# Dissolving the stage for nodes without edges of a four-layer graph kernel into its three convolutions

## The chip, the cores and the metric

One core of one Trainium2 chip. The metric is the device time of one execution in microseconds (us); the time before is the median of three runs. Names: TensorE is PE in the profile (its weight loads PEld), VectorE DVE, ScalarE ACT, GpSimd POOL, SyncE SP.

## The reference

A graph of 50000 nodes with 128 features and 50000 edges, sorted by their target `dst`; the sources `src` are random. Four layers follow one another, each ending in a residual addition and a layer norm:

```python
def conv(h, l):                     # layer 0, called three times
    m = mlp(concat([h[dst], h[src] - h[dst]]), phi_w1[l], ...)
    agg = segment_sum(m, dst) / max(deg, 1)
    return mlp(agg, psi_w1[l], ...)
pr = x @ proj_w + proj_b
h = relu(conv(x, 0)) + pr
h = relu(conv(h, 1)) + h
x = layernorm(x + conv(h, 2))
x = layernorm(x + attention(x, src, dst))      # gated skip, layer norm, PReLU
x = layernorm(x + gcn2(x, src, dst, edge_weight))
x = layernorm(x + gcn3(x, src, dst))
```

Since every target of an edge may repeat and many nodes are no target at all, there are two kinds of rows: nodes with edges, whose values come out of segment sums over the sorted edges, and nodes without edges. For the latter the sum is empty, so `conv` gives the same constant vector for all of them, and the layers reduce to work on the node's own row.

## The kernel before, in words

The work is tiled in 98 groups (`GROUPS`) of 512 edges or nodes (`GROUP`), four tiles (`TILES`) of 128. Tables `t.h1`, `t.h2`, `t.x1`, `t.x2s` in HBM have 2*ROWS rows of 128 features: the first half in the order of the edges (only the last or first edge of a target holds a valid row), the second half, from `NODE0`, by node number, for the nodes without edges. A gather by source must know at which row the source's value stands. That number, its place, is kept in `t.place`.

Stages run one after the other, each in a block of its own with all engines in step at its end:

- `constants` (L227) loads weights and makes small products of them.
- `segments` (L364) finds by scans over the sorted targets the degree of each target and the first and last edge of its segment, and writes rows of masks and inverses to HBM. It fills `t.place` for all nodes with NODE0 + node.
- `edge_masks` (L888).
- `node_space` (L572), the node stage. POOL scatters the places of all segments' ends into `t.place`: 56 steps of seven indirect DMAs (L653), each of 128 rows; then it fetches the places of the sources, 42 steps of seven (L670). Beside it, in the same 98 steps and six more, the other engines make the rows of the nodes without edges for h1, h2, x1 and x2s (a projection, transposes, three layer norms, a gate with tanh, gamma and beta, PReLU). In each step POOL raises the variances of three norms (a tile of 12 columns) to the power -0.5 (L643), and DVE waits for it.
- `conv_pass` (L987), three times: the convolutions. Per group POOL issues four indirect DMAs for the source rows (L1075); in the first convolution also four for the target rows from x and one that fetches the last 98 columns of places (L1103). PE transposes the rows (L568), multiplies by w_src and w_own (L1149, L1150), phi_w2 (L1168), psi_w1 (L1134), psi_w2 (L1157) and, in the first, proj_w (L1160). ACT evicts with bias and relu, DVE scans the segments (L1279 for the sums, L1248 to carry a target's own column along its segment) and divides by the count (L1284). The third ends in residual and layer norm. Second goes backward over the groups.
- `attention_pass`, and `gcn_pass` four times.

The order of the instructions is written out by hand: every engine has a function `step(i, u)` that holds, for a group g = i - lag, the pieces of work of that engine, in the order of its queue; `run_steps` (L75) peels the first steps, loops over the rest and adds a tail for the lags. Engines wait for each other with semaphores that count groups. Every engine executes its queue in order, so a wait holds up all that stands behind it. In a convolution PE is at step i for group i, ACT and DVE at the same step, and POOL gathers up to three groups ahead (it waits for `turned`, the transposes of group g - 4).

```python
def live(i, lag):
    if isinstance(i, int) and not 0 <= i - lag < GROUPS:
        return None
    return i - lag
```

## Time and profile before

| | |
|---|---|
| median of 3 runs | 9394.54 us (9392.67 to 9396.32) |
| the profiled execution | 9391.69 us, span 9389.7 us |
| mean granted clock share of TensorE | 0.793 |
| busy: PE, DVE, ACT, POOL | 7707.5, 6266.7, 4198.3, 5860.0 us |
| indirect DMAs issued by POOL before the attention stage | L653 x392, L670 x294, L1075 x1568, L1103 x98 |
| moved by DMA | 1273.63 MB, mean 136 GB/s |

How to read the profile: the trace gives each instruction's start and duration on its engine; a group of the lines' view has the instruction's line, engine and operation, its output and inputs, how often it ran, its busy time and the mean duration of one, and the idle time of the engine just before it with what ended it ("issue": the engine waited for nothing that the profile shows). Busy shares are of the whole span; here the stages have different bounds, so the windows' view, cut at the stages' borders, says more.

### The profile page before, as it was taken

Reading aid. Unit: us, or ns where it says so; the run is one execution under the profiler, and the core shown is the slowest. Engines: PE = TensorE matmul, PEld = TensorE weight load, DVE = VectorE, ACT = ScalarE, POOL = GpSimd, SP = SyncE. Lnnn points to the kernel's source line nnn. Section 1 sums busy time; section 2 is a strip of 40 time slices with the busy share of each in tenths; the row PEclk is TensorE's granted clock in tenths of the full one; section 3 lists DMA queues with packets and bytes.
Section 4 is the critical chain, followed back from the end, with each engine's and each line's share of the span. In section 5 each row is a group of like instructions: output and inputs, shape, how many; then the busy total and the mean of one; then the engine's idle time right before and its main releaser. Section 6 shows DMA issues by size and latency. Waiting matters only on the chain. (4 is left out here: it accounts for less than half of the span.)

```text
span 9389.7 us, 143164 instructions
## 1 busy us (share of the span) xinstructions
PE 7707.5 (82%) x26311; PEld 4179.4 (45%) x26311; DVE 6266.7 (67%) x18740; ACT 4198.3 (45%) x8828; POOL 5860.0 (62%) x6603
## 2 busy tenths in 40 slices
PE   4555567999989999999899999979987779975554
PEld 3445553444444444444566666644432225542222
DVE  5777772222244445666799999978988878875555
ACT  3666664444434444555444454445543335530000
POOL 4877777777744444444455555548866546657777
PEclk7666668999999999999867776769985559985555
DMA  3333334555545554555222222227777768863332
GB/s 84 96 93 99 102 97 120 146 146 146 146 141 153 151 151 139 152 153 154 82 74 77 74 76 75 73 76 225 231 203 187 185 176 269 270 208 103 105 103 85
DMA packets 1505118, 1273.63 MB, mean 136 GB/s; under 512 B 318039, under 2 KB 1216596, under 8 KB 1504988
## 3 DMA queue, kind: packets, MB, share of 16 engines
q1 hardware_dynamic: 1349164, 1034.55, 36.4%
q0 software_dynamic: 150528, 236.27, 11.0%
q10 hardware_dynamic: 5296, 1.42, 0.1%
q8 instruction: 39, 0.64, 0.0%
q14 instruction: 91, 0.75, 0.0%
HBM read 751.78 MB, written 529.56 MB: 136 GB/s over the span
## 5 line engine op out<-in xcount | busy, mean ns | idle before, releaser
L1075 POOL DMA_INDIRECT conv_src_rows<-t_h,conv_at_src x784 | 806.7, 1029 | 305.9 <-issue 190.0
L1580 ACT ACTIVATE gcn_y<-bank 64x512 f32<-64x512 f32 (+1 forms) x392 | 232.7, 594 | 1369.5 <-PE bank L1517 1369.5
L713 PE MATMUL bank<-wskip,node_x1T 128*128 128x128 f32 x784 | 303.8, 491 | 523.3 <-ACT node_x1T L743 523.3
L1212 ACT ACTIVATE conv_phi<-bank,phi_b 128x512 f32<-128x512 f32 x588 | 404.0, 687 | 656.1 <-PE bank L1150 656.1
L1268 DVE SCALAR_TENSOR_TENSOR conv_hT<-bank,proj_b,conv_convT 128x512 f32<-128x512 f32 x98 | 73.6, 751 | 846.2 <-ACT conv_convT L1226 846.2
L1502 PE MATMUL bank<-ident,gcn_summed 128*128 128x128 f32 (+1 forms) x1568 | 338.0, 356 | 360.9 <-DVE gcn_summed L1622 353.8
L1149 PE MATMUL bank<-conv_srcT,w_src 128*128 128x512 f32 x1176 | 607.7, 599 | 5.2 <-ACT conv_srcT L1187 3.9
L1150 PE MATMUL bank<-conv_ownT,w_own 128*128 128x512 f32 x1176 | 604.4, 596 | 0.0
L1517 PE MATMUL bank<-gcn_degree,l_row 1*64 1x512 f32 (+1 forms) x784 | 589.6, 841 | 0.0
L1516 PE MATMUL bank<-gcn_agg,gcn_w 128*128 128x512 f32 (+2 forms) x784 | 581.0, 833 | 0.0
L653 POOL DMA_INDIRECT t_place<-node_stage,node_stage_row x392 | 468.2, 1194 | 155.6 <-issue 107.1
L1134 PE MATMUL bank<-conv_mean,psi_w 128*128 128x512 f32 x1176 | 555.1, 594 | 2.6 <-ACT conv_convT L1226 2.6
L1157 PE MATMUL bank<-conv_psi,psi_w 128*128 128x512 f32 x1176 | 553.2, 593 | 2.0 <-ACT conv_psi L1197 2.0
L1168 PE MATMUL bank<-conv_phi,phi_w 128*128 128x512 f32 x1176 | 553.7, 593 | 0.0
L1279 DVE TENSOR_TENSOR_SCAN conv_total<-conv_mask,conv_total,bank 128x512 f32<-128x512 bf16 x291 | 372.4, 1280 | 267.0 <-PE bank L1168 259.1
L1489 PE MATMUL bank<-ident,gcn_y 64*128 64x64 f32 (+1 forms) x1568 | 276.0, 314 | 308.9 <-DVE gcn_res L1670 212.6
L1794 POOL DMA_INDIRECT att_src_rows<-t_x,att_at_src x392 | 445.9, 1137 | 108.9 <-issue 105.9
L1698 DVE TENSOR_TENSOR_SCAN gcn_agg<-gcn_mask,gcn_agg,bank 128x512 f32<-128x512 bf16 (+1 forms) x388 | 494.3, 1274 | 9.2 <-PE bank L1502 4.3
L1649 DVE TENSOR_SCALAR gcn_rows<-gcn_res,gcn_ln_scale,gcn_ln_shift 128x128 f32<-128x128 f32 x784 | 220.9, 355 | 409.7 <-DMA out<-gcn_rows,gcn_at_out 381.2
L1443 POOL DMA_INDIRECT gcn_src_rows<-t_x2s,gcn_at_src x392 | 423.4, 1080 | 112.7 <-issue 102.3
L1489 PEld LDWEIGHTS bank<-ident,gcn_y 64*128 64x128 f32 (+1 forms) x1568 | 196.9, 177 | 622.3 <-issue 571.5
L1443 POOL DMA_INDIRECT gcn_src_rows<-t_y1s,gcn_at_src x392 | 381.7, 974 | 146.6 <-issue 95.5
(327 smaller groups left out, 20863.5 us busy)
## 6 DMA issues: line engine op xcount, KB each, us to landing
conv_inv<-inv_count SPq DMA_DIRECT2D x294, 256.0 KB
t_h<-node_h_rows SPq DMA_DIRECT2D x196, 256.0 KB
t_h<-conv_rows SPq DMA_DIRECT2D x196, 256.0 KB, 3.3
gcn_mask<-same_next SPq DMA_DIRECT2D x392, 128.0 KB
gcn_res_rows<-t_x SPq DMA_DIRECT2D x196, 256.0 KB, 2.9
node_x_rows<-x SPq DMA_DIRECT2D x98, 256.0 KB, 3.4
t_x<-node_x_rows SPq DMA_DIRECT2D x98, 256.0 KB
t_x2s<-node_x_rows SPq DMA_DIRECT2D x98, 256.0 KB
```

The costliest lines, as they stand in the source:

```text
L653: pool.indirect_dma_start(t.place[:, :], bass.IndirectOffsetOnAxis(ap=stage_row[s][:, j:j + 1], axis=0), stage[s][:, j, :], None, bounds_c ...
L1075: pool.indirect_dma_start(rows_[:, j * D:(j + 1) * D], None, table[:, :], bass.IndirectOffsetOnAxis(ap=index[:, j:j + 1], axis=0))\
L1134: pe.matmul(b_psi[h][:, :], c.psi_w1[l][:, h * P:(h + 1) * P], mean[s][:, :], start=True, stop=True).then_inc(S["psi_hid"], 1)
L1149: pe.matmul(b_phi[h][:, :], c.w_src[l][:, h * P:(h + 1) * P], srcT[s][:, :], start=True, stop=False)
L1150: pe.matmul(b_phi[h][:, :], c.w_own[l][:, h * P:(h + 1) * P], ownT[u][:, :], start=False, stop=True).then_inc(S["phi_hid"], 1)
L1157: last = pe.matmul(b_conv[:, :], c.psi_w2[l][:, h, :], psi[s][h][:, :], start=(h == 0), stop=(h == HALVES - 1))
L1168: last = pe.matmul(b_msg[:, :], c.phi_w2[l][:, h, :], phi[s][h][:, :], start=(h == 0), stop=(h == HALVES - 1))
L1443: pool.indirect_dma_start(src_rows[s][:, j * wide:(j + 1) * wide], None, table[:, :], bass.IndirectOffsetOnAxis(ap=at_src[u8][:, j:j + 1], ...
L1489: last = pe.transpose(b_rows[:, j * out_wide:(j + 1) * out_wide], y[s][0:out_wide, j * P:(j + 1) * P], c.ident[0:out_wide, 0:out_wide])
L1516: pe.matmul(b_product[0:out_wide, :], c.gcn_w[n][:, :], agg[s][0:wide, :], start=True, stop=False)
L1517: pe.matmul(b_product[0:out_wide, :], bias_row, degree[m][0:1, :], start=False, stop=True)\
L1698: dve.tensor_tensor_scan(agg[s][0:wide, flow], mask[u][0:wide, flow], b_agg[0:wide, flow], 0.0 if begin else agg[1 - s][0:wide, entry], AL ...
```

## The change

`node_space` is gone. Places are made in a new stage `places`, and the rows of the nodes without edges are made in the convolutions.

- `places`: a histogram of the targets on TensorE. Node n is split into low = n & 127 and high = n >> 7; for each of the 392 columns of edges DVE makes a one-hot tile of low (128x128, bf16) and of high (128x392, bf16), and the product of the two, summed in one bank over all 392, is the number of edges of every node. Sums over partitions (a product with a triangle of ones and one with ones) and a scan give the number of edges ahead of every node; since the edges are sorted, its place follows. One DMA writes `t.place`, now two numbers per row.
- The places of the sources are all fetched in the convolutions: two of each group's four columns in the first, the other two in the second (`FETCHED`), three groups ahead there.
- The first convolution also makes, per group, h1, h2 and x1 of 512 nodes: a projection of x read as columns (a second copy of the input, `x_columns`), four transposes, an addition for h2, and an own layer norm with a root on ACT.
- The second and third make x2s of 49 groups each, one group of nodes for every two steps (`run_lane_steps`, "lane"): transposes, skip and gate as products of whole columns, tanh, two layer norms, PReLU. Their roots, and the third convolution's own, are now a power on POOL in each step (12 columns), one step behind; the gamma and beta operations of the lane are on POOL too (`affine`).
- `segments` no longer computes the ends and starts of segments.

```diff
+def run_lane_steps(eng, step, slots, peeled, tail, left=0):
+    def lane_of(i):
+        def lane(lag):
+            m = i - lag
+            return m // 2 if m % 2 == 0 and 0 <= m // 2 < LANE_GROUPS else None
+        return lane
...
-def node_space(nc, a, c, e, t, bank):
...
+def places(nc, a, c, e, t, bank):
+    BATCHES = COLS // COUNT_BATCH
...
+            @block.tensor
+            def _(pe):
+                for b in range(BATCHES):
+                    pe.wait_ge(S["one_hot"], b + 1)
+                    for j in range(COUNT_BATCH):
+                        last = pe.matmul(b_count[:, 0:COLS], low_hot[b % 4][:, j, :], high_hot[b % 4][:, j, :],
+                                         start=(b == 0 and j == 0), stop=(b == BATCHES - 1 and j == COUNT_BATCH - 1))
+                    last.then_inc(S["counted"], 1)
+                pe.wait_ge(S["copied"], 1)
+                pe.wait_ge(S["filled"], 1)
+                pe.matmul(b_upto[:, 0:COLS], upto[:, :], count[:, :], start=True, stop=True)
+                pe.matmul(b_column[:, 0:COLS], c.ones[:, :], count[:, :], start=True, stop=True).then_inc(S["summed"], 1)
...
+                for b in range(BATCHES):
+                    if b >= 4:
+                        dve.wait_ge(S["counted"], b - 3)
+                    for j in range(COUNT_BATCH):
+                        at = slice(b * COUNT_BATCH + j, b * COUNT_BATCH + j + 1)
+                        dve.tensor_scalar(low_hot[b % 4][:, j, :], low_line[:, :], low[:, at], None, ALU.is_equal)
+                        last = dve.tensor_scalar(high_hot[b % 4][:, j, :], high_line[:, :], high[:, at], None, ALU.is_equal)
+                    last.then_inc(S["one_hot"], 1)
...
 conv_pass, SyncE
+                        if first_layer:
+                            wait_alone(sp, S["passed"], T["projected"], g - 3)
+                            sp.dma_start(n_columns[s][:, :], columns_of(a["x_columns"], g)).then_inc(T["columns_in"][s], 16)
+                            wait_alone(sp, S["passed"], T["centred"], g - 3)
+                            sp.dma_start(tiles(n_rows[s][:, :]), node_rows(a["x"], 0, g)).then_inc(T["rows_in"][s], 16)
...
 conv_pass, GpSimd
+                    if not first_layer and (not isinstance(i, int) or i >= 4):
+                        wait_alone(pool, S["passed"], S["spread"], i - 3)
+                        pool.tensor_tensor(root[u % 2][:, :, :], spread[u % 2][:, :, :], power[:, :, :], ALU.pow)\
+                            .then_inc(S["root"], 1)
...
                         gather(src_rows[s], at_src[u8], src_table, S["gathered"], s)
                         if first_layer:
                             gather(own_rows[s], at_own[u8], a["x"], S["own_in"], s)
-                            wait_alone(pool, S["passed"], S["place_read"], g - 3)
-                            pool.indirect_dma_start(place[s][:, 0, :], None, t.place[:, :],
-                                                    bass.IndirectOffsetOnAxis(ap=at_place[u8][:, 0:1], axis=0))\
-                                .then_inc(S["place_in"][s], 16)
+                            fetch(g, s, u8)
+                        if l == 1 and (not isinstance(g, int) or g + fetch_ahead < GROUPS):
+                            fetch(g + fetch_ahead, (u + fetch_ahead) % 4, (u8 + fetch_ahead) % 8)
+                    m = lane(13)
+                    if m is not None and not first_layer:
+                        s = ((u - 13) % 4) // 2
+                        affine(pool, T, c, m, n_normed, n_gam, n_aff[s])
...
 conv_pass, TensorE
+                        g = live(i, 1)
+                        if g is not None:
+                            s = (u - 1) % 4
+                            pe.wait_ge(T["columns_in"][s], landed(g, s, 4, 16))
+                            wait_from(pe, T["hT"], g)
+                            pe.matmul(b_own[:, :], c.proj_w[:, :], n_columns[s][:, :], start=True, stop=True)\
+                              .then_inc(T["projected"], 1)
+                        g = live(i, 2)
+                        if g is not None:
+                            pe.wait_ge(T["hT"], g + 1)
+                            wait_from(pe, T["h1_rows"], g)
+                            transpose_tiles(pe, b_src, n_hT[u % 2], c).then_inc(T["turned"], 1)
+                    else:
+                        m = lane(3)
...
+                            transpose_tiles(pe, b_own, n_rows[s], c).then_inc(T["turned"], 1)
+                        m = lane(5)
...
+                            transpose_tiles(pe, b_src, n_mixedT, c).then_inc(T["mix_turned"], 1)
+                        m = lane(4)
...
+                            pe.matmul(b_src[:, :], c.wskip[:, :], n_xT[:, :], start=True, stop=True)
+                            pe.matmul(b_own[:, :], c.gate_wide[:, :], n_xT[:, :], start=True, stop=True).then_inc(T["logit"], 1)
...
 conv_pass, VectorE
+                def lane_gate(i, u, lane):
+                    here, there = spread[u % 2], root[(u - 1) % 2]
+                    last = None
+                    if isinstance(i, int) and i == 0:
+                        dve.wait_ge(S["filled"], 1)
+                    else:
+                        wait_alone(dve, S["passed"], S["root"], i)
...
```

## Rows read from the trace of the kernel before

**Rows 1.** Stages: node stage, three convolutions; columns start:end, length, busy per engine, PEclk, DMA
```profile
91.00:1449.00 1358.00, 786.21 (x3332) 656.61 (x3332) 959.67 (x4020) 852.29 (x1961) 1051.32 (x990) 0.65 0.35 96
1449.00:2609.00 1160.00, 1072.41 (x3309) 520.15 (x3310) 265.30 (x292) 474.73 (x778) 890.81 (x1274) 0.99 0.50 143
2609.00:3594.00 985.00, 942.61 (x2776) 454.76 (x2774) 458.00 (x504) 444.63 (x693) 408.65 (x495) 0.98 0.49 146
3594.00:4547.00 953.00, 932.63 (x2744) 450.06 (x2744) 623.68 (x1666) 544.63 (x1079) 435.91 (x489) 0.99 0.54 148
```

**Rows 2.** Timeline at the two borders of the node stage: start, us
```profile
91.13 0.16 POOL L636 MEMSET node_spread<- 128x12 f32 x2 [56.87 <-POOLq L217]
...
1448.92 0.36 SPq L1032 DMA_DIRECT2D conv_mask<-same_prev  x1
```

**Rows 3.** Lines of POOL in the first convolution, 1700:2500
```profile
L1075 POOL DMA_INDIRECT conv_own_rows<-x,conv_at_own x276 | 260.4, 944 | 84.1 <-issue 84.1
...
L1103 POOL DMA_INDIRECT conv_place<-t_place,conv_at_place x69 | 65.1, 944 | 21.0 <-issue 21.0
```

**Rows 4.** Timeline of PE at full clock, one step of the first convolution
```profile
2559.92 0.60 PE L568 MATMUL bank<-ident,conv_src_rows 128*128 128x128 f32 x4
2560.35 1.88 PE L1134 MATMUL bank<-conv_mean,psi_w 128*128 128x512 f32 x4
2562.07 0.60 PE L568 MATMUL bank<-ident,conv_hT 128*128 128x128 f32 x4
```

**Rows 5.** Lines of PE and of POOL in the second convolution, 2700:3500
```profile
L1134 PE MATMUL bank<-conv_mean,psi_w 128*128 128x512 f32 x340 | 160.0, 593 | 0.0
...
L1075 POOL DMA_INDIRECT conv_src_rows<-t_h,conv_at_src x338 | 329.8, 976 | 132.7 <-issue 82.5 <-POOL conv_at_src L1083 50.2
L1083 POOL COPY conv_at_src<-e_src_at_end 128x4 int32 x85 | 15.6, 184 | 322.6 <-PE bank L568 322.6
```

**Rows 6.** Lines of POOL in the third convolution, 3700:4400
```profile
L1075 POOL DMA_INDIRECT conv_src_rows<-t_h,conv_at_src x296 | 320.8, 1084 | 116.7 <-issue 73.0 <-POOL conv_at_src L1083 43.7
```

**Rows 7.** Lines of the whole span: pieces that move into the convolutions
```profile
L653 POOL DMA_INDIRECT t_place<-node_stage,node_stage_row x392 | 468.2, 1194 | 155.6 <-issue 107.1 <-POOL node_stage L650 48.4
...
L643 POOL TENSOR_TENSOR node_root<-node_spread,node_power 128x12 f32<-128x12 f32 x104 | 241.9, 2326 | 20.4 <-DVE node_spread L543 18.9
...
L560 ACT ACTIVATE node_x_rows<-node_xc,node_ln_shift,node_ln_scale 128x128 f32<-128x128 f32 x392 | 161.4, 482 | 47.2 <-DVE node_ln_shift L553 25.0 <-DVE node_res L882 17.4
...
L864 POOL TENSOR_TENSOR att_aff<-att_gam,beta_row 128x512 f32<-128x512 f32 x98 | 152.4, 1555 | 10.6 <-POOL att_gam L859 4.5
...
L859 POOL TENSOR_TENSOR att_gam<-att_normed,gamma_row 128x512 f32<-128x512 f32 x98 | 126.6, 1291 | 291.8 <-ACT att_normed L560 291.8
...
L540 DVE BATCH_NORM_AGGREGATE node_ln_moments<-node_ln_stats 128x2 f32<-128x6 f32 x1176 | 111.6, 157 | 39.0 <-DVE node_ln_stats L536 22.2
...
L536 DVE BATCH_NORM_STATS2 node_ln_stats<-node_xc 128x6 f32<-128x128 f32 x392 | 85.5, 281 | 3.3
...
L882 DVE SCALAR_TENSOR_TENSOR node_res<-node_neg,minus_prelu,node_pos 128x512 f32<-128x512 f32 x98 | 73.7, 752 | 3.5
...
L878 DVE SCALAR_TENSOR_TENSOR node_pos<-node_aff,node_x_rows 128x512 f32<-128x512 f32 x98 | 67.2, 686 | 0.0
```

**Rows 8.** Timeline of DVE: single-source operations, f32 and bf16
```profile
22.59 0.48 DVE L322 TENSOR_SCALAR hid_wide<-ones,hid_empty 128x128 f32<-128x128 f32 x2
...
42.31 0.36 DVE L463 TENSOR_SCALAR seg_row<-seg_last 128x392 bf16<-128x392 f32 x1
42.58 0.36 DVE L464 TENSOR_SCALAR seg_elsewhere<-seg_last 128x392 f32<-128x392 f32 x1
```

**Rows 9.** Timeline of PE at half clock, start of the third convolution
```profile
3604.75 1.91 PE L1150 MATMUL bank<-conv_ownT,w_own 128*128 128x512 f32 x2
```

**Rows 10.** Timeline of POOL in the last steps of the node stage
```profile
1434.33 2.27 POOL L643 TENSOR_TENSOR node_root<-node_spread,node_power 128x12 f32<-128x12 f32 x1 [2.93 <-DVE node_spread L543]
1439.24 2.27 POOL L643 TENSOR_TENSOR node_root<-node_spread,node_power 128x12 f32<-128x12 f32 x1 [2.65 <-DVE node_spread L543]
```

More of the change, by code:

```diff
@@ L83, in run_steps, with lane @@
         step(i, i % slots)
+def run_lane_steps(eng, step, slots, peeled, tail, left=0):
[4 more added lines that the diff above has]
+        return lane
+    for i in range(peeled):
+        step(i, i % slots, lane_of(i))
+    with eng.Fori(peeled // slots, GROUPS // slots - left) as k:
+        for s in range(slots):
+            def lane(lag, s=s):
+                return None if (s - lag) % 2 else k * (slots // 2) + (s - lag) // 2
+            step(slots * k + s, s, lane)
+    for i in range((GROUPS // slots - left) * slots, GROUPS + tail):
+        step(i, i % slots, lane_of(i))
 def live(i, lag):
@@ L463, in _ @@
                 dve.tensor_scalar(row16[2][:, :], last[:, :], FAR, None, ALU.mult)
-                dve.tensor_scalar(elsewhere[:, :], last[:, :], -float(NOWHERE), float(NOWHERE), ALU.mult, ALU.add)
-                link(dve.tensor_tensor(data[0][2][:, :], first[:, :], pos[:, :], ALU.mult))
-                dve.tensor_tensor(e.place_row[:, :], elsewhere[:, :], dst[1][:, :], ALU.add)
                 for d in range(2):
@@ L509, in _ @@
                 dve.tensor_tensor(rdeg[:, :, :], kept[:, :, :], below[:, :, :], ALU.add)
[L510 to L517 removed]
+                dve.reciprocal(inv_count[:, :], count[:, :]).then_inc(S["computed"], 1)
 class LayerNorm:
@@ new lines, in places @@
+        low, high, scaled, node, one, before = (sb(n, [P, COLS]) for n in ("low", "high", "scaled", "node", "one", "before"))
+        src_high = sb("src_high", [P, COLS])
+        upto = sb("upto", [P, P])
+        low_hot = [sb(f"low_hot{s}", [P, COUNT_BATCH, P], BF16) for s in range(4)]
+        high_hot = [sb(f"high_hot{s}", [P, COUNT_BATCH, COLS], BF16) for s in range(4)]
+        count, running, ahead, through, gap, empty, moved, extra = (
+            sb(n, [P, COLS]) for n in ("count", "running", "ahead", "through", "gap", "empty", "moved", "extra"))
@@ L1023, in _, with step @@
             def _(sp):
-                def step(i, u):
+                def step(i, u, lane):
                     g = live(i, 0)
@@ L1113, in _, with step @@
             def _(pe):
-                def step(i, u):
+                def step(i, u, lane):
                     g = live(i, 0)
@@ L1287, in step @@
                         s = (u - 5) % 2
[L1288 to L1295 removed]
+                        wait_alone(dve, S["passed"], S["rows"], g - 1)
@@ new lines, in lane_gate @@
+                    g = live(i, 4)
+                    if g is not None and last_layer:
+                        s = u
+                        dve.wait_ge(S["x_in"][s], landed(g, s, 4, 16))
+                        dve.wait_ge(S["h_turned"], g + 1)
+                        wait_from(dve, S["rows"], g - 3)
+                        dve.tensor_tensor(res[s][:, :], b_rows[:, :], x_rows[s][:, :], ALU.add).then_inc(S["residual"], 1)
+                        dve.wait_ge(S["residual"], g + 1)
+                        last = layernorm_stats(dve, S, S["stats"], S["moments"], g, res[s], ln[s % 2], here[:, 0, :])
@@ L1298, in gcn_pass @@
+                    if last is None:
+                        last = dve.memset(here[:, 0, :], 1.0)
+                    last.then_inc(S["spread"], 1)
+                run_lane_steps(dve, step, 4, 16, 5 if first_layer else 12)
 def gcn_pass(nc, c, e, r, t, bank, n, table, out_table, out):
```

790 lines of the change are left out of this document (414 added, 376 removed).

## The prediction, made before the change was run

> **What bounds the kernel now.** I first cut the span into its stages [rows 1]. The node stage runs from 91.1 to 1448.9 us [rows 2]: 1357.8 us, a seventh of the span, in which no engine is full: POOL is busy for 1051 us, DVE for 960, and TensorE, at a mean clock share of 0.65, for 786. What holds it together is POOL, which issues 392 scatters and 294 fetches and raises 104 tiles to a power. The three convolutions are different. In the first, POOL's lines show nine indirect DMAs per group of 512 edges, each 0.944 us with 0.30 us of "issue" behind it, and no other wait worth naming: 69 groups in 800 us, 11.6 us each [rows 3]. TensorE is busy for 1072 of 1160 us there, close behind. In the second and third TensorE is the bound: 943 of 985 and 933 of 953 us at the full clock [rows 1]. Step by step, four transposes take 0.43 us of its time and four 128x512 instructions 1.72 [rows 4]; a step of the second convolution is twenty such instructions and eight transposes, 9.43 us, and 340 instructions of L1134 in 800 us are 85 steps of 9.41 [rows 5]. POOL, by contrast, sits idle for 322.6 of those 800 us waiting for TensorE's transposes [rows 5]: 3.8 us a group. So the change takes work out of a stage that nothing covers and puts it into three stages, of which one has no free POOL, and two have no free TensorE.
>
> **The change, part by part.**
>
> Removed: the node stage, −1357.8 us. With it go all 392 scatters; the fetches of places do not go, they all move into the first two convolutions. In the segment stage some twenty DVE operations of 0.36 us and more [rows 8] go: −8, an estimate.
>
> Added, the stage of places. For each of 392 columns DVE makes two one-hot tiles (128x128 and 128x392, bf16 in and out, scalar from a pointer) and TensorE one bf16 matmul of 392 columns. DVE: a 128x392 operation with an immediate starts 0.27 us after its neighbour [rows 8]; a pointer costs 0.066 us (752 against 686 ns for the same tile with and without one, L882 and L878) [rows 7]. So at that rate the wide tile is 0.34, the narrow one some 0.20, and the pair 0.54: 212 us for 392, the upper end. If 16-bit tiles on both sides cost no time per element, only a fixed 0.13 each, it is 102, the lower end. TensorE: four f32 instructions of 512 columns take 1.72 us [rows 4], two at half clock 1.71 of spacing (their span is 1.91) [rows 9]. One instruction of 392 columns at half clock is so at most 0.65 us; if a bf16 product needs half the passes of such an instruction, 0.33, and 0.07 for its weights makes 0.40. No row has a bf16 matmul. Both engines are likely near 0.40 per column, so I take 155 us, nearest to TensorE's half rate; ends 102 and 255. The Trainium skill (VectorE: DVE Perf Modes, section "The perf-mode tier table") has bf16 `tensor_scalar` at four elements a cycle against two in f32; by that the pair would be 0.39 and the loop 151 us, and by the f32 rate 212. Around the loop: 5 us of stage border, 6 for the iotas, masks and casts, 8 for the chain of eleven 128x392 operations, 5 for the store and its wait. Sum 179.
>
> First convolution: POOL issues ten indirect DMAs instead of nine, +1.25 us (0.944+0.30) [rows 3]. On TensorE one projection (two instructions, 0.86) and four transposes (0.43) are added: 10.75 becomes 12.0 us, still below POOL's. DVE gains an addition to h1, one to x, four statistics and their sums, some 3.0 us, on 2.7 per group (265 over 98); ACT gains a bias, a copy, a root and four applications, some 3.1, on 4.8 [rows 1, 7]: both below half or two thirds of the step. SP issues ten DMAs a step instead of five, at 0.36 us each [rows 2], which fits. But the same indirect DMA costs 0.944 us here, 0.976 in the second convolution and 1.084 in the third, where DVE has a group's statistics to do [rows 3, 5, 6], and 1.194 in the node stage [rows 7]. The new statistics bring that into the first: ten times 0.07 is my middle, 0 and 0.25 the ends. The Trainium skill (SBUF — State Buffer, section "SBUF: two separate sides") says that VectorE and GpSimd share a port pair under an exclusive lock and that a VectorE operation with two ports keeps GpSimd from writing its descriptors; if the four statistics (0.87 us) held POOL for their whole length, the step would grow by 0.87 rather than 0.7. I take 11.65 → 13.6 us: +191 us for 98 groups.
>
> Second convolution: POOL's step becomes six indirect DMAs of 1.25 (7.5), three small copies and their waits (0.7), the power of 12 columns, 2.33 [rows 7] and 0.15 to the next, and half of an affine pair, (1.291+1.555+0.1)/2 = 1.47 [rows 7]: 12.15 us. With 0.11 more per indirect, as in the third convolution now, 12.8. TensorE's step becomes 9.43 + half of (eight transposes 0.86, four 512-column instructions 1.72) = 10.7. DVE 4.7+3.2 and ACT 4.5+3.2 are below. POOL is the bound: 3.8 us of idleness are used up and 3.4 are added. +3.4×98 = +330. The new waits stand in DVE's queue: it asks for POOL's power in each step before it makes factors and statistics, and behind that wait lies its next scan, which TensorE needs. The power is asked for one step after the spread is ready, and 4.7 us of own scan and mean lie between on DVE, so 2.33 us are hidden; cost 0. ScalarE's negative part waits for POOL's affine pair, which POOL issues at the end of every second step, and queued behind it is the next copy of srcT, which TensorE's hidden product needs; TensorE has 2.1 us to spare per step, so this too costs 0 while POOL sets the pace.
>
> Third convolution: no fetches. POOL: 5.0 + 0.3 + 2.5 + 1.5 + contention 0.5 = 9.8. TensorE 10.75. DVE 6.4+3.2 = 9.6, ACT 5.6+3.2 = 8.8 [rows 1, 7] (per pair of groups DVE adds 0.75+0.69+0.69, two norms of 1.42 and their factors; ACT two norms of 1.65, four copies, a tanh, a relu). With three engines within 1.2 us of each other and waits in both directions I take 11.0: +1.54×98 = +151.
>
> Ends of the second and third: the lane of node rows runs on for about eight steps after the last group; such drained steps took 4.9 us in the node stage [rows 10]. +40 each. In the drain nothing else runs, so this lies on the path. Attention and after: unchanged.
>
> Sum, against the profiled run (span 9389.7, run 9391.7): 9391.7 − 1357.8 − 8 + 179 + 191 + 330 + 40 + 151 + 40 = 8957.9. The median of the runs is 2.8 above that run, so 8961; I say **8960 us**, 4.6% less.
>
> **The rivals.**
> *Lockstep.* The root wait, with DVE at 9.6 and ACT at 8.8 of 10.7 us, does not hide: a late spread delays POOL's power, that delays DVE's scan, that TensorE's product. For it: in-order queues, and the affine pair on POOL falls in every second step only, which makes POOL's odd steps of the third convolution 11.2 us. Against it: 4.7 us of slack on DVE. Price: half of the power per step, 1.2 us, in both later convolutions, 235 us: about 9190; half of that, 9080, is as likely.
> *Cheap.* Contention stays away (DVE's new operations in the first two read one or two tiles as those that cost 0.976 do), and the third runs at TensorE's 10.75: −69 −64 −25, and −40 in the histogram: about 8770.
> *Clock.* TensorE's clock share is 0.98 to 0.99 in the convolutions and 0.65 in the node stage, where it waits for half of the time [rows 1]. In the second convolution it would now wait 2.1 of 12.8 us. At half clock its step is 21.4 us, but then it waits for nothing; in a mix of half and half 16 us a step, +3.2×98: about 9270. Against it: in the first convolution it waited for 1 us of each step and stayed at 0.99.
> *Slower than before.* One mechanism: VectorE's work starves POOL's issue. Sixteen indirect DMAs per group stand on the path in the first two convolutions, so each 0.1 us on all of them costs 157 us. From 8960 the old time is reached at +0.28 us each, a mean of about 1.3 us. The dearest row, 1.194 beside a DVE busy for 71% [rows 7, 1], gives +0.18 over my values in the first and +0.14 in the second: +250, 9210. At 1.35 us it would be about 9430, slower. Nothing in the rows goes so far.
> *It does not do what it says:* places need the fetches all the same, but the fetches that move are 294 of 686 and the scatters vanish; I see no room for no change.
>
> **How the numbers follow.** Forecast 0.58, lockstep 0.20, cheap 0.13, clock 0.04, slower 0.04, elsewhere 0.01 near no change. The forecast's own range by the bounds (histogram −53 to +100, first convolution −69 to +176, second −64 to +100) is 8830 to 9120. The range of 8 in 10 takes in most of lockstep and half of cheap: 8780 to 9170. A measurement of this kernel can tell 0.2% (19 us) from no change. Faster 0.95, within 0.2% 0.01, slower 0.04.
>
> **What would show it.** Between the masks and the first convolution a stage of about 180 us, with DVE and TensorE alternating; its loop tells the price of a bf16 pair. Steps (98 copies of L1187's successor over the stage): 13.6, 12.8 and 11.0 us. POOL without waits in the first two, TensorE without waits in the third. The indirect DMA at 1.0 to 1.1 us in all. If POOL waits for DVE's spread in the second, or DVE for the power, lockstep holds; if the mean of an indirect exceeds 1.2, contention; if the clock share falls below 0.9, the clock. I am wrong if the three stages together add less than 550 us or more than 950.

## The result, and the profile after

| | before | after |
|---|---|---|
| median of 4 runs each | 9395.4 us | 9246.7 us (9236.4 to 9262.8) |
| the profiled execution, its span | 9391.7, 9389.7 us | 9245.0, 9243.3 us |
| mean granted clock share of TensorE | 0.793 | 0.82 |

The ratio is 0.9844, with a 95% interval of 0.9828 to 0.9859: faster by 1.6%, where 4.6% was forecast. The change gained 149 us, not 435, and the result lies 77 us above the range.

First the windows' view of the kernel after, cut at the first instruction of each stage: the places, then the three convolutions. The columns are those of [rows 1].

```profile
83.80:256.60 172.80, 107.10 (x396) 42.23 (x396) 164.52 (x808) 0.00 (x0) 1.68 (x5) 0.77 0.01 3
256.60:1662.60 1406.00, 1214.96 (x3928) 603.26 (x3928) 543.91 (x1480) 762.01 (x1470) 1071.12 (x1372) 0.98 0.68 211
1662.60:2976.50 1313.90, 1109.02 (x3332) 544.07 (x3332) 718.39 (x1773) 719.22 (x1324) 1065.92 (x1092) 0.94 0.47 137
2976.50:4402.20 1425.70, 1127.19 (x3332) 544.75 (x3332) 971.41 (x2801) 822.46 (x1617) 851.29 (x701) 0.94 0.45 126
```

One correction to the reading of before: [rows 1] cut the stages at round numbers, and at 2609 the first convolution was still in its last steps, so that their 15 us and the short stage of edge scalars behind them were counted with the second. Cut at the same kind of instruction (POOL's first copy of the second convolution at 2635.7, SP's first load of the third at 3590.1), the convolutions took 1186.8 (with the edge scalars), 954.4 and 956.8 us before. So they grew by 219, 360 and 469 us, where the prediction had 191, 370 and 191 with its drains. The head of the kernel up to the first convolution shrank by 1192 us (1187 predicted), and attention with all behind it takes 4841 us as before (4843). **Nearly all of the miss, 278 of 287 us, is the third convolution**: 71 groups in 1000 us are 14.1 us a step, not 11.0.

The waits' view of the third convolution after (3200:4200; us in total, times, longest) says where its time goes:

```profile
POOL conv_root L1008 <- DVE conv_spread L554: 313.6, 71, 5.8
ACT conv_phi L1212 <- PE bank L1088: 282.1, 142, 4.3
...
PE bank L579 <- DVE conv_res L1399: 187.2, 72, 3.5
DVE conv_total L1328 <- PE bank L1137: 174.6, 71, 3.5
```

TensorE, the bound before, waits 2.6 us a step for `conv_res`, DVE's residual addition. DVE waits 2.5 us a step for TensorE's sum. POOL waits for DVE, and no wait for its root is among DVE's. Two engines that wait for each other, neither of them full, are a loop. The timeline over two steps shows its stations:

```profile
3505.37 1.28 DVE L1328 TENSOR_TENSOR_SCAN conv_total<-conv_mask,conv_total,bank 128x512 f32<-128x512 bf16 x1 [1.50 <-PE bank L1137]
3506.84 0.69 DVE L1333 TENSOR_TENSOR conv_mean<-conv_total,conv_inv 128x512 f32<-128x512 f32 x1 [0.20 <-DVE conv_total L1328]
...
3508.38 0.69 DVE L1399 TENSOR_TENSOR conv_res<-bank,conv_x_rows 128x512 f32<-128x512 f32 x1
...
3509.22 0.63 PE L579 MATMUL bank<-ident,conv_convT 128*128 128x128 f32 x4 [1.79 <-DVE conv_res L1399]
...
3517.68 1.28 DVE L1328 TENSOR_TENSOR_SCAN conv_total<-conv_mask,conv_total,bank 128x512 f32<-128x512 bf16 x1 [3.32 <-PE bank L1137]
...
3519.16 1.99 DVE L1333 TENSOR_TENSOR conv_mean<-conv_total,conv_inv 128x512 f32<-128x512 f32 x1 [0.20 <-DVE conv_total L1328]
3519.31 1.28 POOL L686 TENSOR_TENSOR conv_n_gam<-conv_n_normed,gamma_row 128x512 f32<-128x512 f32 x1
3520.82 1.45 POOL L691 TENSOR_TENSOR conv_n_aff<-conv_n_gam,beta_row 128x512 f32<-128x512 f32 x1 [0.22 <-POOL conv_n_gam L686]
3521.08 1.21 DVE L562 TENSOR_TENSOR conv_ln_scale<-conv_root,e_is_end 128x4 f32<-128x4 f32 x1
...
3522.50 0.69 DVE L1399 TENSOR_TENSOR conv_res<-bank,conv_x_rows 128x512 f32<-128x512 f32 x1
...
3523.24 1.12 PE L579 MATMUL bank<-ident,conv_convT 128*128 128x128 f32 x4 [3.50 <-DVE conv_res L1399]
...
3535.28 1.28 DVE L1328 TENSOR_TENSOR_SCAN conv_total<-conv_mask,conv_total,bank 128x512 f32<-128x512 bf16 x1 [1.42 <-PE bank L1137]
```

DVE's scan needs the product at the end of TensorE's step. Behind it stand mean, root wait, factors and the residual addition, which reads the one bank `b_rows`. TensorE may not transpose the next `convT` into that bank before the addition is done, and in its queue those transposes stand ahead of the hidden products from which the next sum comes. From scan to transposes (DVE's part of the loop) passed 3.85 us in the first of the two steps and 5.56 in the second, and from the transposes to the next scan (TensorE's part) 8.46 and 12.04. That is 12.3 and 17.6 us; the mean of the stage is 14.1. In the kernel before, the addition stood ahead of the scan. In the second step the mean took 1.99 us instead of 0.69 and a scale of four columns 1.21 instead of 0.15, both while POOL's affine pair ran. After that longer stall TensorE's next products ran at the lower of its two levels, two in 1.92 us, where the step before had 1.02, and the windows' view has a clock share of 0.50 there:

```profile
3509.68 1.02 PE L1087 MATMUL bank<-conv_srcT,w_src 128*128 128x512 f32 x2
...
3524.15 1.92 PE L1087 MATMUL bank<-conv_srcT,w_src 128*128 128x512 f32 x2
```

```profile
3523.00:3527.00 4.00, 3.76 (x8) 2.21 (x9) 3.59 (x23) 0.49 (x2) 0.00 (x0) 0.50 0.59 180
```

The other stages. The stage of places (lines' view, 84:256) is DVE's, one pair of one-hot tiles every 0.39 us, and TensorE waits for it:

```profile
L659 DVE TENSOR_SCALAR place_high_hot<-place_high_line,place_high 128x392 bf16<-128x392 bf16 x392 | 123.4, 315 | 0.0
L621 PE MATMUL bank<-place_high_hot,place_low_hot 128*128 128x392 bf16 x392 | 105.5, 427 | 84.3 <-DVE place_high_hot L659 84.3
L658 DVE TENSOR_SCALAR place_low_hot<-place_low_line,place_low 128x128 bf16<-128x128 bf16 x392 | 96.8, 247 | 0.0
```

In the first convolution (lines of POOL, 500:1300; 58 steps, 13.8 us each) the ten indirect DMAs cost what they did in [rows 3], and it is the small copies that have grown:

```profile
L980 POOL DMA_INDIRECT conv_src_rows<-x,conv_at_src x231 | 225.4, 976 | 61.6 <-issue 61.1
L980 POOL DMA_INDIRECT conv_own_rows<-x,conv_at_own x231 | 218.4, 945 | 70.4 <-issue 70.4
L971 POOL DMA_INDIRECT conv_place<-t_place,conv_at_place x116 | 110.6, 954 | 35.3 <-issue 35.3
L988 POOL COPY conv_at_own<-e_dst 128x4 int32 x58 | 27.8, 479 | 0.0
L989 POOL COPY conv_at_src<-e_src 128x4 int32 x58 | 26.4, 455 | 0.0
L976 POOL COPY conv_at_place<-e_src_place 128x2 int32 x58 | 23.7, 409 | 0.0
L965 POOL COPY e_fetched<-conv_place 128x4 f32 x58 | 15.3, 263 | 0.2
```

Before they took 195, 184, 182 and 177 ns. The second convolution (1900:2700; 63 steps, 12.7 us) is POOL's from end to end, with no wait for another engine where [rows 5] had 322.6 us of it:

```profile
L980 POOL DMA_INDIRECT conv_src_rows<-t_h,conv_at_src x252 | 280.0, 1111 | 85.2 <-issue 61.7 <-POOL conv_at_src L991 23.5
L1008 POOL TENSOR_TENSOR conv_root<-conv_spread,conv_power 128x12 f32<-128x12 f32 x63 | 147.3, 2338 | 0.7
L971 POOL DMA_INDIRECT conv_place<-t_place,conv_at_place x126 | 119.1, 945 | 38.4 <-issue 38.4
L686 POOL TENSOR_TENSOR conv_n_gam<-conv_n_normed,gamma_row 128x512 f32<-128x512 f32 x31 | 39.5, 1275 | 0.7
L691 POOL TENSOR_TENSOR conv_n_aff<-conv_n_gam,beta_row 128x512 f32<-128x512 f32 x31 | 39.2, 1263 | 4.7 <-POOL conv_n_gam L686 3.4
```

### The profile page after: what moved, and what is told of

Same layout as the page of the kernel before. It is cut to its first block and busy times, and to the rows that moved or that the text cites. A ratio compares the mean times of both kernels' runs of the same rounds, so it can differ in the third digit from the quotient of the medians.

```text
span 9243.3 us, 141006 instructions
## 1 busy us (share of the span) xinstructions
PE 7533.0 (81%) x25143; PEld 3832.3 (41%) x25143; DVE 6350.5 (69%) x19105; ACT 4186.0 (45%) x8728; POOL 6066.7 (66%) x6527
## 3 DMA queue, kind: packets, MB, share of 16 engines
q0 software_dynamic: 137984, 235.27, 10.8%
q10 hardware_dynamic: 5360, 1.99, 0.1%
## 5 line engine op out<-in xcount | busy, mean ns | idle before, releaser
L1008 POOL TENSOR_TENSOR conv_root<-conv_spread,conv_power 128x12 f32<-128x12 f32 x218 | 543.5, 2493 | 492.0 <-DVE conv_spread L554 462.2
L1072 PE MATMUL bank<-conv_mean,psi_w 128*128 128x512 f32 x1176 | 585.3, 622 | 124.0 <-ACT conv_convT L1258 124.0
L1087 PE MATMUL bank<-conv_srcT,w_src 128*128 128x512 f32 x1176 | 643.2, 630 | 13.9 <-issue 8.7
L1576 POOL DMA_INDIRECT gcn_src_rows<-t_x3s,gcn_at_src x392 | 379.0, 967 | 144.8 <-issue 94.6
L1599 POOL DMA_INDIRECT out<-gcn_rows,gcn_at_out x392 | 390.4, 996 | 107.4 <-issue 89.9
```

Of the source, the lines that this page charges most:

```text
L1008: pool.tensor_tensor(root[u % 2][:, :, :], spread[u % 2][:, :, :], power[:, :, :], ALU.pow)\
L1072: pe.matmul(b_psi[h][:, :], c.psi_w1[l][:, h * P:(h + 1) * P], mean[s][:, :], start=True, stop=True).then_inc(S["psi_hid"], 1)
L1087: pe.matmul(b_phi[h][:, :], c.w_src[l][:, h * P:(h + 1) * P], srcT[s][:, :], start=True, stop=False)
L1576: pool.indirect_dma_start(src_rows[s][:, j * wide:(j + 1) * wide], None, table[:, :], bass.IndirectOffsetOnAxis(ap=at_src[u8][:, j:j + 1], ...
```

## The experiments

The stages are divided by barriers, so one kernel can test another theory in each convolution; times of stages are between first instructions, as above. The residual addition of the third is called "late" where it stands as in the change, and "first" where it stands ahead of the scan.

**The addition first.** Line L1399 with its three waits goes ahead of the scan:

```diff
+                    g = live(i, 4)
+                    if g is not None and last_layer:
+                        ...
+                        dve.tensor_tensor(res[s][:, :], b_rows[:, :], x_rows[s][:, :], ALU.add).then_inc(S["residual"], 1)
                     g = live(i, 1)
                     if g is not None:
                         ...
                         dve.tensor_tensor_scan(total[s][:, flow], ...
```

> Only the third convolution is touched: DVE's residual addition stands ahead of the scan of the sums again, as in the kernel before. Theory A (a loop through the one bank that the residual addition reads: TensorE's products of a step, scan, mean, factors and addition on DVE, then TensorE's transposes into that bank): TensorE's wait of 2.6 us a step for the addition goes, the step falls from 14.1 to 11.0 to 11.8 us, the stage from 1426 to 1110 to 1190 us, the run from 9247 to some 8950 to 9020. Rival B (lockstep on POOL's power: DVE's root wait sets the pace): the wait only moves to another place, the stage falls by less than 60 us. Rival C (POOL's affine pair stretches DVE's operations by the shared port): every second step stays long, the stage falls by 60 to 150 us, and the mean stays near 1.3 us.

8946.4 us (ratio to before 0.953, interval 0.9514 to 0.9546), 4 us under what was expected. The stage fell from 1425.7 to 1126.8 us, and the other stages moved by a microsecond or two. The wait for `conv_res` is gone, 74 or 75 steps stand in 800 us (10.8 each), and TensorE has no idle time (lines of PE, 3150:3950):

```profile
L1087 PE MATMUL bank<-conv_srcT,w_src 128*128 128x512 f32 x296 | 151.3, 593 | 0.0
...
L579 PE MATMUL bank<-ident,conv_convT 128*128 128x128 f32 x296 | 44.4, 273 | 0.0
```

Theory A holds. Rival B falls, and so does rival C as the only cause: POOL's power, its affine pair and all root waits are still in the program. One more thing changed with the order: the mean takes 0.69 us again and the scale 0.16 (lines of DVE, 3150:3950), though the pair is still on POOL. It now runs beside DVE's statistics and no longer beside these two.

**The addition between mean and gate.** The same lines, put behind the mean and ahead of the gate:

```diff
                        dve.tensor_tensor(mean[s][:, :], total[s][:, :], inv[m][:, :], ALU.mult).then_inc(S["mean"], 1)
+                    ...
+                        dve.tensor_tensor(res[s][:, :], b_rows[:, :], x_rows[s][:, :], ALU.add).then_inc(S["residual"], 1)
                     if first_layer:
                         lane_first(i, u)
                     else:
                         lane_gate(i, u, lane)
```

> Only the third convolution is touched: the residual addition stands behind the scan and the mean, but ahead of the root wait and the norms' factors. Theory A: the loop is shortened by the factors and what they wait, some 1.0 to 1.5 us of the 14.1: stage from 1426 to about 1280 to 1330 us, a half-way house between the change and the version with the addition first. Rival B (the root wait sets the pace wherever the addition stands): less than 60 us, and the same as the version with the addition first.

9053.9 us in one run. The stage took 1230.4 us, 11.8 a step: 195 of the 299 us come back, more than expected. The addition escapes not only the factors but also the scale, which POOL still stretches (L562 0.72 us), and the rhythm shifts so that the affine pair no longer meets the mean (0.72 us). The clock in 3150:3950 is 1.00, where the change has 0.95. So the length of DVE's part of the loop sets the pace, as theory A wants.

**Powers and copies.** Three edits, one in each convolution. The third takes a product for the power, the second raises 8 columns, and in the first the additions of `h2_row` and `empty_row` are left out:

```diff
-                        pool.tensor_tensor(root[u % 2][:, :, :], spread[u % 2][:, :, :], power[:, :, :], ALU.pow)\
+                        some, raised = (slice(0, 3), ALU.mult) if last_layer else (slice(1, 3), ALU.pow)
+                        pool.tensor_tensor(root[u % 2][:, some, :], spread[u % 2][:, some, :], power[:, some, :], raised)\
...
-                        dve.tensor_tensor(tiles(n_h2[s4][:, :]), tiles(n_h1[s4][:, :]), c.h2_row...
+                        dve.tensor_copy(n_h2[s4][:, :], n_h1[s4][:, :])\
```

> Three edits, one in each convolution, read stage by stage. Third: the power is replaced by a product (2.34 us of POOL become some 0.2), so its roots are no roots. Rival B (lockstep on the power) wants 150 us or more less there; theory A wants less than 40, as DVE's spread is what POOL waits for. Second: the power is raised for 8 columns instead of 12, the third norm's 4 being unused there; if POOL is the bound as predicted, its step of 12.7 falls by 0.78 us and the stage by 65 to 85 us; if TensorE or a loop bounds it, under 20. First: DVE's two additions of a row to h1 and x become plain copies, so these rows are not added; if operations of DVE with two inputs in SBUF hold up POOL's small copies (479, 455, 409, 263 ns against 184 to 195 before), the copies return to 0.2 to 0.25 and the stage falls by 50 to 80 us; if it is only that DVE works at all, the copies stay and the stage moves by under 15 us.

9025.7 us in one run. *Second:* 1237.3 us, 76.6 less, in the range of the POOL bound; the power of 8 columns takes 1679 ns. *Third:* 1324.4 us, 101 less, between the two answers. DVE had not waited for the root, so this is no lockstep. The rows show another part: the scale takes 0.15 us instead of 0.70 and the mean 1.15 instead of 1.29, 0.68 us of the loop's 14.1. In 44 steps from 3100 on, DVE's part is 3.98 us on average, where the change has 4.66, and TensorE's part 9.24 instead of 9.43, as fewer steps fall to the lower clock. The rest of the 101 us is not in these steps. *First:* 40 us less, also between the answers. Two copies came back, two did not (lines of POOL, 500:1300):

```profile
L989 POOL COPY conv_at_src<-e_src 128x4 int32 x60 | 26.8, 447 | 0.0
L965 POOL COPY e_fetched<-conv_place 128x4 f32 x60 | 23.7, 395 | 0.2
L988 POOL COPY conv_at_own<-e_dst 128x4 int32 x60 | 12.1, 202 | 0.0
L976 POOL COPY conv_at_place<-e_src_place 128x2 int32 x60 | 11.7, 196 | 0.0
```

The four fell from 1.61 to 1.24 us, and the step by 0.4: POOL's time goes into the step one to one. The other two still meet work of DVE: 51 of the 60 copies into `at_src` run mostly beside the plain copy that stands in for the addition and take 0.45 us, and 45 of the 60 into `e_fetched` beside the mean, 0.41 us in the median. So a plain copy holds POOL too, and the edit could give back only a part.

**The affine pair on DVE**, in both later convolutions, with the addition first. Call and buffers stay, the engine and the lag change:

```diff
-                    m = lane(13)
-                    if m is not None and not first_layer:
-                        s = ((u - 13) % 4) // 2
-                        affine(pool, T, c, m, n_normed, n_gam, n_aff[s])
+                    m = lane(9)
+                    if m is not None:
+                        s = ((u - 9) % 4) // 2
+                        affine(dve, T, c, m, n_normed, n_gam, n_aff[s])
```

> Third: the addition first, and the affine pair of the lane moved from POOL to DVE; second: the affine pair moved as well. Second: POOL's step loses its half pair (1.27 + 0.1 us a step) and falls from 12.7 to 11.3, the stage by 120 to 140 us, as long as DVE (about 9.5 us a step with it) has room. Third, against the version with the addition first: if the shared port matters there, the mean returns from 1.3 to 0.7 us and the scale from 0.69 to 0.15 us, and the stage gains 20 to 80 us although DVE has 0.75 us a step more to do; if it does not, the stage is the same or up to 70 us longer.

8813.1 us in one run. Second: 1181.2 us, 132.7 less, as the POOL bound gives; the indirect DMAs now take 1042 ns instead of 1111. Third: 1125.8 us, 1.0 less than with the pair on POOL. TensorE is the bound at 10.8 us a step. The mean had no stretch left to lose: it was at 0.69 us in the version with the addition first already, so this run says nothing of what a stretched mean costs.

**The affine pair alone on DVE**, in the third, the addition late:

```diff
-                    if m is not None and not first_layer:
+                    if m is not None and l == 1:
                         ...
                         affine(pool, T, c, m, n_normed, n_gam, n_aff[s])
...
+                    m = lane(9)
+                    if m is not None and last_layer:
+                        ...
+                        affine(dve, T, c, m, n_normed, n_gam, n_aff[s])
```

> Third convolution alone: the affine pair goes from POOL to DVE, while the residual addition stays behind the sums. With the addition first the same edit gained nothing (1126.8 and 1125.9 us). Theory A (the stretched mean and scale cost time only because the addition stands behind them in the loop): the mean returns from 1.29 to 0.7 us and the scale from 0.70 to 0.15, 1.15 us a step of 14.1, and the stage falls from 1426 to 1300 to 1340 us. Rival (the order alone, the port plays no part): under 30 us. Rival (the port alone): down to the 1127 us of the version with the addition first.

The stage took 1279.7 us, 146 less and 12.4 a step. The mean is back at 0.69 us and the scale at 0.155, and the clock in 3150:3950 at 1.00. With the versions above, the four cells are:

| third convolution, us | pair on POOL | pair on DVE |
|---|---|---|
| addition late | 1425.7 | 1279.7 |
| addition first | 1126.8 | 1125.8 |

The pair on POOL costs 146 us with the addition late and 1 us with it first. Half of the 299 us is the order by itself, half is what the order exposes: DVE's part of the loop is 1.13 us a step shorter than in the change, and TensorE's part 0.54, the price of the lower clock behind the long stalls. The lower row does not show a stretched mean that costs nothing, since there the pair meets other work of DVE. Yet the whole run took 9236.6 us, only 10 less than the change: attention and the rest, without an edit, took 4977 us instead of 4841. Two runs below look into that.

**POOL relieved**, on the version with both edits: in the first convolution one table of ten indices per group, and one copy from it; in the second the power of 8 columns in every second step.

```diff
-                        stage_place(g, s)
-                        pool.tensor_copy(at_own[s][:, :], e.dst[:, cols])
-                        pool.tensor_copy(at_src[s][:, :], e.src[:, cols]).then_inc(S["staged"], 1)
+                        pool.tensor_copy(at_all[s][:, :], e.index[:, bass.ds(g, 1), :]...).then_inc(S["staged"], 1)
...
+                        elif u % 2 == 0:
+                            pool.tensor_tensor(root[0][:, 1:3, :], spread[0][:, 1:3, :], power[:, 1:3, :], ALU.pow)...
+                        else:
+                            pool.sem_inc(S["root"], 1)
```

> The version with the addition first and the affine pair on DVE, with POOL relieved in the first two convolutions. First: one copy of ten indices out of one table takes the place of three copies of 2, 4 and 4. Theory POOL-bound: 479 + 455 + 409 ns become one copy of 200 to 450, so the step falls from 13.8 to about 12.8 us and the stage from 1406 to 1300 to 1330, where TensorE's 12.0 us a step is not yet reached; if it is TensorE or DVE that bounds it, under 20 us. Second: the power of 8 columns (1.68 us) in every second step only, instead of 12 columns (2.34) in each: POOL's step of about 11.3 us falls by 1.5, below TensorE's 10.7, so the stage goes from 1181 to 1090 to 1125 us and POOL begins to wait for TensorE; if POOL is not the bound there any more, under 20 us. Third: as before, about 1126. Sum 8620 to 8700 us.

**8683.6 us** (8683.0 to 8689.1, 4 runs), 0.9247 of before, interval 0.9232 to 0.9263: it beats both kernels. First convolution 1325.4 us, 80 less; the single copy costs 192 ns (lines of POOL, 500:1300), and the step is 12.9 us. It fell by 0.9 us where the copies shrank by 1.2; 0.2 of that went back into the ten indirect DMAs, those of the source rows now at 1.010 us instead of 0.976.

```profile
L971 POOL COPY e_fetched<-conv_place 128x4 f32 x62 | 12.7, 205 | 0.2
L994 POOL COPY conv_at_all<-e_index 128x10 int32 x62 | 11.9, 192 | 0.0
```

Second: 1126.8 us, 54 less than the 1181.2 and just above the expected 1125; it is now TensorE's, at 10.7 us a step, like the third with 1125.9.

**The kernel before, with the addition late** and no lane at all. The block of addition and statistics stands behind the mean, and ScalarE's root at the end of its step.

```diff
                         dve.tensor_tensor(mean[s][:, :], total[s][:, :], inv[m][:, :], ALU.mult).then_inc(S["mean"], 1)
+                    g = live(i, 4)
+                    if g is not None and last_layer:
+                        ...
+                        dve.tensor_tensor(res[s][:, :], b_rows[:, :], x_rows[s][:, :], ALU.add).then_inc(S["residual"], 1)
+                        ...
+                        layernorm_stats(dve, S, S["stats"], S["moments"], g, res[s], ln[s % 2], spread[s % 2][:, :]).then_inc(S["spread"], 1)
```

> The kernel before, with one move in its third convolution: the residual addition and its statistics stand behind the mean instead of ahead of the scan of the sums, and ScalarE's root at the end of its step, so that this wait holds up nothing of ScalarE. No lane of node rows is there. Theory A: the loop is TensorE's transposes to the end of the sum's products, about 8.2 us (9.46 less the turned rows 0.43 and psi 0.86), then scan 1.28 + 0.2, mean 0.7, addition 0.7, waits 0.3, in all 11.3 us instead of 9.5: the stage goes from 953 to 1110 to 1150 us, the run from 9390 to 9550 to 9590. Rival (the order costs only together with the lane's work and waits): under 40 us.

9489.9 us in one run against 9393.0: the stage took 98 us more, neither under 40 nor the 160 to 200 of theory A. The loop is there, at 10.5 us a step instead of 9.5, but shorter than I had worked out. The timeline of one turn:

```profile
4107.40 1.28 DVE L1270 TENSOR_TENSOR_SCAN conv_total<-conv_mask,conv_total,bank 128x512 f32<-128x512 bf16 x1 [3.27 <-PE bank L1168]
...
4110.31 0.63 PE L568 MATMUL bank<-ident,conv_convT 128*128 128x128 f32 x4 [0.85 <-DVE conv_res L1282]
...
4117.90 1.28 DVE L1270 TENSOR_TENSOR_SCAN conv_total<-conv_mask,conv_total,bank 128x512 f32<-128x512 bf16 x1 [3.45 <-PE bank L1168]
```

DVE's part is 2.91 us and TensorE's 7.59, not 3.1 and 8.2: I had taken 0.86 us for the products of psi that lie outside the loop, and they are four, 1.72 us [rows 4]. From here the loop of the change can be added up. TensorE's part gets the lane's transposes in one step (7.59 + 0.86 = 8.45, measured 8.46) and the lane's four products in the other (7.59 + 1.72 = 9.31), 8.9 on average. DVE's part is 3.85 and 3.2 with the pair on DVE, together 12.4 us, as measured. With the addition between mean and gate it is 2.9, together 11.8, as measured too. In the change it is 3.85 in one step and 5.4 to 5.6 in the other, 4.7 on average, which makes 13.6. The last half microsecond is the clock: read step by step from 3200 to 3900, half of the steps with the lane's four products keep 9.3 us for TensorE's part, the other half take 10.8 or 12.0, and the average of all steps is 9.43. 4.66 + 9.43 is 14.1.

**The affine pair alone, once more and timed**, the same kernel without a further edit.

> The kernel with the affine pair of the third convolution alone on DVE, once more and timed. Its third convolution took 1280 us instead of 1426, yet the profiled run ended only 10 us earlier, as attention and what follows took 4977 us instead of 4841, at a lower granted clock and with no edit there. If that is a matter of the one run, the later stages take 4840 to 4845 us here and the run 9095 to 9105 us in the median; if it belongs to this program, they take some 4975 again and the run 9230 to 9240.

9232.1 us (9226.9 to 9238.7, 4 runs), 0.9832 of before: it belongs to the program. Attention and the rest took 4969 us. The waits of DVE in attention name no other engine (4360:5960; the second line is the same view and window of the kernel of the next run, which holds an extra bit of code):

```profile
DVE att_prod L2092 <- issue: 117.9, 20, 6.8
```

```profile
DVE att_prod L2095 <- issue: 9.7, 21, 0.5
```

And the page's table of DMA queues has 210 packets of the instruction queue, the change 110:

```profile
q14 instruction: 210, 1.72, 0.1%
```

```profile
q14 instruction: 110, 0.90, 0.0%
```

**DVE's code shifted.** The same kernel with 64 memsets of one column in the stage of places:

```diff
                 dve.wait_ge(S["filled"], 1)
+                for n in range(64):
+                    dve.memset(shifted[:, n:n + 1], 0.0)
                 dve.tensor_copy(low_line[:, :], low_int[:, :])
```

> The kernel with the third convolution's affine pair alone on DVE, and 64 memsets of one column each in DVE's code of the stage of places, some 4 to 9 us of work there, which only shift where DVE's later code lies. Theory D (place of the code: in that kernel DVE stands for 118 us in 20 waits of up to 6.8 us named issue at one line of attention, and the instruction queue moves 210 packets instead of 110): with the code shifted the packets are again some 110, attention and what follows take 4840 to 4845 us instead of 4970, and the run takes 9095 to 9120 us. Rival (DVE's work in the third convolution itself, or the clock, carries over into attention): 4970 us and 210 packets again, the run at 9235 to 9245 us. The third convolution takes 1275 to 1285 us either way.

9098.9 us in one run; 110 packets of instructions; third convolution 1282.2 us, attention and the rest 4840.4. Theory D's forecast came out and its rival's did not: the 128 to 136 us went with the place of DVE's code. With the code well placed, moving the pair alone is worth what its stage says, some 148 us.

## Why the prediction was wrong, point by point

- **Node stage and segments removed, places 179 us: right.** The stage took 172.8 us. Its loop makes 392 pairs in some 154 us, 0.39 us each. The Trainium skill (VectorE: DVE Perf Modes, section "The perf-mode tier table") has bf16 operations of this kind at four elements a cycle, from which the estimate of 0.39 and 151 us came; by that rule the trace agrees. The sum's 155 us of the loop had come by TensorE's price, though, and the bound is DVE's: the right number with the wrong engine.
- **First convolution +191: 219.** POOL is the bound, as said. The contention term of 0.7 us a step was to fall on the indirect DMAs, which stayed at 0.945 to 0.976 us (0.15 us in all); it fell on the four small copies, 0.87 us. The timeline shows a copy of 128x2 at 0.67 us beside an addition of DVE that reads two tiles in SBUF. So the port figure cited there, 0.87 us from the statistics, fits in size, but by luck: beside the statistics a copy took 0.18 us (25 copies of source indices in 500:1300), and where it fell wholly beside an addition mostly 0.66 to 0.77. The Trainium skill (SBUF — State Buffer, section "SBUF: two separate sides") also counts a VectorE operation with two SBUF inputs against a GpSimd operation that reads SBUF among those that lock the port pair; by that rule the trace agrees, with copies of 0.18 us that take 0.66.
- **Second convolution +330 and 40 for its drain: 360.** POOL's step of 12.8 us was 12.7. Taking away the power of 4 columns gave 76.6 us and the affine half pair 132.7, so the terms hold one by one. The root wait, priced at 0 as hidden, is not wholly hidden: DVE stood in it 23 times in 1900:2700, for 27.7 us and up to 1.8 at a time. It cost nothing, because POOL sets the pace.
- **Third convolution +151 and 40: 469. This is the step that failed**: "With three engines within 1.2 us of each other and waits in both directions I take 11.0". The step took 14.1 us. Of the waits only the new ones were examined, for the root and for POOL's affine pair, and DVE has no wait for the root in this stage. The diff also moves the residual addition from ahead of the scan to the end of the gate, and this was costed at nothing without a word. Whoever asks of each moved instruction who waits for it and what it now stands behind comes to the single bank, to TensorE's transposes and to the loop. The three convolutions together added 1048 us, more than the 950 that the prediction had named as its sign of being wrong. With the addition first, and all the rest of the change in place, the stage took 1127 us where the prediction had 1144, and the run 8946 where it had 8960. That the run came so near is luck in part: 28 us too little in the first convolution stand against 10 too much in the second and some 20 in the third, whose step was 10.8 us, the figure of the rival called cheap. The prediction's sum, added up again, is also 8956.9 and not 8957.9.
- **Lockstep** gave 9080 to 9190 by way of the power. The time went that way, the mechanism did not: DVE has no wait for `conv_root` in the third stage, and POOL sits idle there for 4.4 us a step.
- **Clock**: the mean share fell to 0.94 in the later two stages, not below 0.9. In the third it follows the stalls of the loop and costs 0.54 us of its 14.1 us step. So the clock was a small part of the miss, by way of the loop and not by the way that the rival had named.

## What to carry to other kernels

Write down, for each instruction that a diff moves in an in-order queue, what it now waits behind and which buffer it releases, and close the loop: the release by engine A, its next product by B, back to A. If every engine of a stage shows idle time, look for the pair that wait for each other, and add up one turn from the timeline. Contention is worth its price only on the engine or the loop that sets the pace: the same affine pair was worth 146 us in one order, where it met the mean in the loop, and 1 us in the other, where it met the statistics and TensorE set the pace. And compare stages, not whole runs, when an edit shifts the code of later stages.

## What was not expected of the hardware

- POOL's copies of 2 to 4 columns take 0.18 us alone, mostly 0.66 to 0.77 wholly beside a 128x512 addition of DVE from SBUF, and 0.45 beside a plain copy of that size; beside statistics they stay at 0.18. In the other direction DVE's mean went from 0.69 to 1.99 us and a scale of 4 columns from 0.15 to 1.21 beside POOL's affine pair. In the change the ten indirect DMAs of the first convolution stayed within 0.03 us of [rows 3].
- DVE's place in the code made attention 128 to 136 us longer: stops of up to 6.8 us named "issue", 20 in 1600 us, all at one line of DVE, with 100 more packets on the instruction queue. 64 small memsets in the stage of places took them away. What in the placement decides is open; only these two positions were compared.
- A power of 12 columns takes 2.34 us on POOL and one of 8 columns 1.68.
